# An audio tower on one core: frames in two parts, the entry to the recurrent layers reordered, one wait narrowed

## The diff under test

- Frames: the rows of 3200 columns are loaded as two column parts, the small weight and the columns of biases ahead of them; PE starts the first four groups when the first part is in. ACT does the relu eviction, DVE only the statistics.
- Ahead of the recurrent layers: the tile `dA` is cleared only in the column that the scan needs, `xnp` and `bc` only in part, `drow` not at all; the selector tile `sel` and the sign of `nega` are made before the norm; the matmuls that first write banks LP, Y, Y + 1 come after the projections of group 0; the broadcast of B for round 0 comes ahead of group 1's norm; group 1's norm and its convolution go partly into round 0.
- In `scan_db`, the product that follows a wide scan waits for the scan before that one, the last that reads the bank it writes.

```diff
-            for k in range(CONTEXT):
-                for lo, hi in FRAME_PARTS:
-                    sp.dma_start(frames[k * D_IN + lo:k * D_IN + hi, 0:B * T_IN - k], x_rows[lo:hi, k:B * T_IN])\
-                        .then_inc(frames_in.sem, 16)
             sp.dma_start(tok_ws[:], tok_w).then_inc(frames_in.sem, 16)
             sp.dma_start(cols[:], cols_d).then_inc(frames_in.sem, 16)
+            for part in range(2):
+                for k in range(CONTEXT):
+                    a, z = (0, FRAMES_A) if part == 0 else (FRAMES_A, B * T_IN - k)
+                    for lo, hi in FRAME_PARTS:
+                        sp.dma_start(frames[k * D_IN + lo:k * D_IN + hi, a:z], x_rows[lo:hi, a + k:z + k])\
+                            .then_inc((frames_in, frames_late)[part].sem, 16)
...
-            pe.wait_ge(frames_in.sem, FRAMES_ALL)
-            with pe.Fori(0, G) as g:
-                now = frames[:, bass.ds(g * (GB * T_IN), GB * T_IN)].rearrange("p (b t) -> p b t", b=GB)[:, :, 0:T]
+            for g in range(G):
+                if g == 0:
+                    pe.wait_ge(frames_in.sem, FRAMES_FIRST)
+                if g == G // 2:
+                    pe.wait_ge(frames_late.sem, FRAMES_LATE)
+                now = frames[:, g * (GB * T_IN):(g + 1) * (GB * T_IN)].rearrange("p (b t) -> p b t", b=GB)[:, :, 0:T]
                 nc.tensor.matmul(bank4(g), tok_ws[:], now, start=True, stop=True).then_inc(tok_mm.sem, 1)
...
@@ pe_round
-                            if at == SLOT["conv"][k]:
+                            if at == max(SLOT["conv"][k], 0 if has_post else 1.5):
+                                if k == 0 and not has_post:
+                                    pre_in_x(j + 1, 0)
                                 pre_in_x(j + 1, k + 1)
@@ PE, ahead of the rounds
-            for k in (LP, Y, Y + 1):
-                nc.tensor.matmul(bank(k), ident[:], xgroup(0), start=True, stop=True)
             pre_center(0)
             pre_var(0)
...
             pre_dtproj(0, None)
+            for k in (LP, Y, Y + 1):
+                nc.tensor.matmul(bank(k), ident[:], xgroup(0), start=True, stop=True)
+            scan_b(0, 0, 0)
             pre_center(1)
             pre_var(1)
-            pre_in_x(1, 0)
-            scan_b(0, 0, 0)
             mamba_rounds(pe, pe_round, pe_post)
@@ ACT, start
+            act.wait_ge(frames_in.sem, FRAMES_FIRST)
+            with act.Fori(0, G) as g:
+                act.wait_ge(tok_mm.sem, tok_mm.at(g))
+                nc.scalar.activation(h[:, g, :], ps[:, g, 0:N], ACT.Relu, bias=col("tok_b")).then_inc(tok_y.sem, 1)
@@ ACT, scan_skip
-                    act.wait_ge(p_stat.sem, p_stat.at(0, 1))
+                    act.wait_ge(p_stat.sem, p_stat.at(1, 1))
@@ ACT, ahead of the rounds
-            pre_square(1)
-            pre_rstd(1)
-            pre_affine(1)
-            for n in range(AHEAD):
-                scan_da(0, 0, n)
+            scan_da(0, 0, 0)
             for n in range(C_AHEAD):
                 scan_cb(0, 0, n)
             scan_bb(0, 0, 0)
+            pre_square(1)
+            scan_da(0, 0, 1)
+            pre_rstd(1)
+            scan_da(0, 0, 2)
+            pre_affine(1)
@@ DVE, start
-            dve.wait_ge(frames_in.sem, FRAMES_ALL)
+            dve.wait_ge(frames_in.sem, FRAMES_FIRST)
             with dve.Fori(0, G) as g:
-                dve.wait_ge(tok_mm.sem, tok_mm.at(g))
-                nc.vector.tensor_scalar(h[:, g, :], ps[:, g, 0:N], col("tok_b"), 0.0, ALU.add, ALU.max)\
-                    .then_inc(tok_y.sem, 1)
                 dve.wait_ge(tok_y.sem, tok_y.at(g))
                 nc.vector.bn_stats(bn[:, g, :], h[:, g, :]).then_inc(tok_stats.sem, 1)
@@ DVE, ahead of the rounds
+            dve.wait_ge(late_in.sem, LATE_ALL)
+            nc.vector.tensor_copy(sel[:], selcol[:, 0:STATES].unsqueeze(2).to_broadcast([P, STATES, P]))
+            dve.wait_ge(a_neg.sem, 1)
+            nc.vector.tensor_scalar(nega[:, :, 0:2 * STATES], nega[:, :, 0:2 * STATES], -1.0, None, ALU.mult)\
+                .then_inc(a_neg.sem, 1)
             norms_dve(dve, 1, lambda s: None)
             dve.wait_ge(ns_out.sem, ns_out.at(2 * G - 1))
-            dve.wait_ge(late_in.sem, LATE_ALL)
-            nc.vector.memset(dA[:], 0.0)
-            nc.vector.memset(drow[:], 0.0)
-            nc.vector.memset(bc[:], 0.0)
-            nc.vector.memset(xnp[:], 0.0)
-            nc.vector.tensor_copy(sel[:], selcol[:, 0:STATES].unsqueeze(2).to_broadcast([P, STATES, P]))\
-                .then_inc(sel_made.sem, 1)
-            dve.wait_ge(a_neg.sem, 1)
-            nc.vector.tensor_scalar(nega[:, :, 0:2 * STATES], nega[:, :, 0:2 * STATES], -1.0, None, ALU.mult).then_inc(a_neg.sem, 1)
+            nc.vector.memset(dA.rearrange("p k i (b t) -> p (k i b) t", t=T)[:, :, 0:1], 0.0)
+            nc.vector.memset(xnp[:, :, 0:TAPS - 1], 0.0)
+            nc.vector.memset(bc[0:32, :, :], 0.0).then_inc(sel_made.sem, 1)
@@ DVE, scan_db
-                    dve.wait_ge(s_h.sem, s_h.at(j, 2 * n - 1 + i))
+                    read = n - 2 if n - 1 in PSET else n - 1
+                    dve.wait_ge(s_h.sem, s_h.at(j, 2 * read + 1 + i))
@@ DVE, round and entry
                     scan_h(j, n)
+                    if n == 0 and not has_post:
+                        pre_normalised(j + 1)
...
             pre_dt(0, 0)
-            pre_normalised(1)
             mamba_rounds(dve, dve_round, dve_post)
```

More of the change, by code:

```diff
@@ L497, in audio_tower @@
         pads = xs[:].rearrange("p g n -> p (g n)")[:, 0:PAD_ROWS * ROW_W]
-        pads_made = count("pads_made")
+        frames_late = count("frames_late", 16)
         pad_in = count("pad_in", 16)
@@ L659, in audio_tower @@
         block = ctx.enter_context(nc.Block())
+        FRAMES_A = G // 2 * GB * T_IN
+        FRAMES_FIRST = 16 * (CONTEXT * len(FRAME_PARTS) + 2)
+        FRAMES_LATE = 16 * CONTEXT * len(FRAME_PARTS)
         @block.sync
@@ L689, in _ @@
             sp.dma_start(wo[:], layers_d[0, :, POST_0:LW_ALL]).then_inc(wo_in.sem, 16)
-            sp.wait_ge(pads_made.sem, 2)
+            sp.wait_ge(consts.sem, 3)
             sp.dma_start(s_rows.rearrange("(q p r) w -> p q (r w)", p=P, r=PAD_ROWS),
@@ L732, in audio_tower @@
         PARAM_ALL = 16 * 3
-        FRAMES_ALL = 16 * (CONTEXT * len(FRAME_PARTS) + 2)
         @block.tensor
         def _(pe):
-            pe.wait_ge(frames_in.sem, FRAMES_ALL)
-            with pe.Fori(0, G) as g:
-                now = frames[:, bass.ds(g * (GB * T_IN), GB * T_IN)].rearrange("p (b t) -> p b t", b=GB)[:, :, 0:T]
+            for g in range(G):
[4 more added lines that the diff above has]
+                now = frames[:, g * (GB * T_IN):(g + 1) * (GB * T_IN)].rearrange("p (b t) -> p b t", b=GB)[:, :, 0:T]
                 nc.tensor.matmul(bank4(g), tok_ws[:], now, start=True, stop=True).then_inc(tok_mm.sem, 1)
-            pe.wait_ge(consts.sem, 1)
+            pe.wait_ge(consts.sem, 3)
             pe.wait_ge(param.sem, PARAM_ALL)
@@ L1234, in _ @@
         def _(act):
-            act.wait_ge(consts.sem, 1)
+            act.wait_ge(consts.sem, 3)
             nc.scalar.preload_act_table_set("natural_log_exp_and_others")
+            act.wait_ge(frames_in.sem, FRAMES_FIRST)
+            with act.Fori(0, G) as g:
+                act.wait_ge(tok_mm.sem, tok_mm.at(g))
+                nc.scalar.activation(h[:, g, :], ps[:, g, 0:N], ACT.Relu, bias=col("tok_b")).then_inc(tok_y.sem, 1)
             act.wait_ge(bn_step.sem, 1)
@@ L1778, in _ @@
             nc.vector.memset(xp[:], 0.0)
-            nc.vector.memset(pads, 0.0).then_inc(pads_made.sem, 1)
-            dve.wait_ge(pads_made.sem, 1)
+            nc.vector.memset(pads, 0.0).then_inc(consts.sem, 1)
+            dve.wait_ge(consts.sem, 1)
             nc.vector.memset(pads.rearrange("p (r w) -> p r w", r=PAD_ROWS)[:, :, P:P + 1], 1.0)\
-                .then_inc(pads_made.sem, 1)
+                .then_inc(consts.sem, 1)
             nc.vector.memset(eps_c[:], EPS).then_inc(consts.sem, 1)
-            dve.wait_ge(frames_in.sem, FRAMES_ALL)
+            dve.wait_ge(frames_in.sem, FRAMES_FIRST)
             with dve.Fori(0, G) as g:
-                dve.wait_ge(tok_mm.sem, tok_mm.at(g))
-                nc.vector.tensor_scalar(h[:, g, :], ps[:, g, 0:N], col("tok_b"), 0.0, ALU.add, ALU.max)\
-                    .then_inc(tok_y.sem, 1)
                 dve.wait_ge(tok_y.sem, tok_y.at(g))
```

## What the kernel has to compute

```python
h = tok(x)                      # 5-step context, linear 115 -> 128, relu, batch norm over all tokens: (32, 121, 128)
h = h + attn(layernorm(h))      # three attentions (strided cross, dot, cosine), gated
h = h + ffn(layernorm(h))       # one fp8-quantised matmul
h = h + mamba(layernorm(h))     # 5 layers, below
h = h + moe_block(layernorm(h)) # attention of 8 heads, then top-1 of 8 experts

for d in range(5):              # a layer of mamba
    xin, z = split(ln(x) @ in_w.T)              # 256 channels each
    xc = silu(causal_conv4(xin)); B, C, dt = project(xc); dt = softplus(dt)
    # 16 states for each channel:
    # h_t = exp(dt * A) * h_(t-1) + (dt * xc) * B_t ;  y_t = sum_n C_t[n] * h_t[n]
    x = x + ((y + D * xc) * silu(z)) @ out_w.T
    x = x + mlp(ln(x))
```

## The kernel as it stood

| | |
|---|---|
| median of 3 runs | 3201.9 us |
| the profiled execution's own time | 3208.18 us |
| its span in the profile | 3205.9 us |
| busy share of PE, DVE, ACT, POOL | 86%, 82%, 64%, 62% |
| granted PE clock over the span, of full speed | 0.926 |
| start of the frame DMAs' issue; first matmul | 1.30 us; 29.02 us |
| last of 8 bn_stats ends | 42.94 us |
| u of group 0 ready (L1707, from 494.14, 2.23 long) | 496.4 us |
| DVE idle ahead of u x B (L2072), ended by PE's broadcast (L952) | 41.5 us in 39 waits |
| one round, from one L2092 to the next (1004.70 to 1059.27) | 54.57 us |

### Its profile

One profiled execution on the slowest core, in us unless ns is written; L12 is line 12 of the kernel. 1 busy time (PEld: TensorE's weight loads), 2 busy tenths in 40 slices (PEclk: granted clock), 3 DMA queues, 4 the chain that ended last, 5 costly groups with the idle time before them and its releaser, 6 DMA issues.

```text
span 3205.9 us, 39324 instructions
## 1 busy us (share of the span) xinstructions
PE 2746.6 (86%) x8208; PEld 1341.6 (42%) x8208; DVE 2635.4 (82%) x3741; ACT 2054.8 (64%) x3806; POOL 2000.9 (62%) x918
## 2 busy tenths in 40 slices
PE   4788667999999999999999999999999986999785
PEld 2566432444444443444444444444444432454353
DVE  2655567999999999999999999999999995444355
ACT  2555356777767777777777777767777764555323
POOL 0000006888888888888888888888888894011121
PEclk8877678999999999999999999999999998787697
DMA  9000012333333333333333333333333332000012
GB/s 276 14 0 0 0 40 70 82 82 87 89 88 82 88 81 84 92 92 80 89 79 100 79 90 84 77 89 89 93 78 87 82 85 104 20 7 7 10 41 66
DMA packets 128813, 231.24 MB, mean 72 GB/s; under 512 B 18199, under 2 KB 118764, under 8 KB 128127
## 3 DMA queue, kind: packets, MB, share of 16 engines
q10 hardware_dynamic: 105600, 180.95, 22.4%
q1 hardware_dynamic: 20402, 45.56, 4.6%
q0 software_dynamic: 2752, 4.04, 0.4%
HBM read 201.53 MB, written 29.46 MB: 72 GB/s over the span
## 4 chain that ended last, share of the span: by engine, by line
PE 35%; DVE 28%; issue 21%; ACT 11%; DVEq 1%; DMA 1%; ACTq 1%; POOL 0%; SPq 0%; POOLq 0%
DVE arena L2086 12%; DVE ps L2072 6%; PE ps L961 6%; DVE arena L2079 6%; PE ps L917 4%; ACT arena L1460 2%; PE ps L1118 2%; PE ps L925 2%; PE ps L933 2%; PE ps L952 2%; ACT L1392 2%; PE ps L1189 1%; PE ps L988 1%; PE ps L806 1%; PE ps L798 1%
## 5 line engine op out<-in xcount | busy, mean ns | idle before, releaser
L1740 POOL TENSOR_TENSOR arena<-arena 128x968 f32<-128x968 f32 x640 | 1582.0, 2497 | 160.8 <-DVE arena L2086 154.7
L2086 DVE TENSOR_TENSOR_SCAN arena<-arena,ps 128x484 f32<-128x484 f32 x1120 | 1236.3, 1145 | 0.0
L961 PE MATMUL ps<-arena,ident 128*128 128x484 f32 x2560 | 1137.7, 570 | 0.8 <-POOL arena L1740 0.8
L1460 ACT ACTIVATE arena<-arena,nega 128x480 f32<-128x480 f32 x1280 | 811.9, 685 | 207.3 <-DVE arena L2086 174.8
L2072 DVE TENSOR_TENSOR ps<-arena,ps 128x484 f32<-128x484 f32 x1120 | 682.2, 656 | 44.8 <-PE ps L952 41.5
L961 PEld LDWEIGHTS ps<-arena,ident 128*128 128x128 f32 x2560 | 482.7, 190 | 484.9 <-issue 465.1
L917 PE MATMUL ps<-arena,wk 128*128 128x484 f32 x640 | 290.4, 576 | 5.8 <-ACT arena L1383 5.8
L952 PE MATMUL ps<-arena,sel 128*128 128x484 bf16 x560 | 207.6, 371 | 82.2 <-DVE ps L2072 81.9
L1699 POOL PARTITION_ALL_REDUCE arena<-arena x1 | 0.4, 380 | 393.5 <-DVE arena L2006 393.5
L1764 POOL DMA_INDIRECT s_rows<-arena x32 | 34.3, 1072 | 299.0 <-DVE arena L2259 291.7
L2079 DVE TENSOR_TENSOR_SCAN arena<-arena 128x968 f32<-128x968 f32 x80 | 186.6, 2333 | 0.0
(11 more groups left out here) (333 smaller groups left out, 3868.7 us busy)
## 6 DMA issues: line engine op xcount, KB each, us to landing
arena<-bc_rows ACTq DMA_DIRECT2D x720, 242.0 KB, 3.2
s_rows<-xs SPq DMA_DIRECT2D x1, 17424.0 KB, 49.2
arena<-w_dram SPq DMA_DIRECT2D x2, 2048.0 KB, 10.1
wp<-layers_dram SPq DMA_DIRECT2D x5, 518.0 KB, 3.7
wk_rows<-arena SPq DMA_DIRECT2D x10, 256.0 KB, 2.0
wk<-wk_rows SPq DMA_DIRECT2D x5, 512.0 KB, 4.3
arena<-moe_rows_dram SPq DMA_DIRECT2D x1, 2560.0 KB, 18.0
arena<-s_rows SPq DMA_DIRECT2D x38, 66.0 KB, 1.8
```

The costliest lines, as they stand in the source:

```text
L961: mm = nc.tensor.matmul(bank(Y + i), ident[:], gq[:, n % DB, i, :], start=False, stop=(n == STATES - 1), skip_group_check=True)
L1460: a = nc.scalar.activation(dA[:, n % DB, i, :].rearrange("p (b t) -> p b t", b=GB)[:, :, 1:T], dt[:, par, i, :].rearrange("p (b t) -> p b ...
L1740: nc.gpsimd.tensor_tensor(gq[:, n % DB, :, :], hs[:, n % DB, :, :], cb[:, n % DB:n % DB + 1, :].to_broadcast([P, 2, N]), ALU.mult)\
L2086: nc.vector.tensor_tensor_scan(hs[:, n % DB, i, :], dA[:, n % DB, i, :], bank(DBP + i), 0.0, ALU.mult, ALU.add).then_inc(s_h.sem, 1)
```

## Forecast, written ahead of the run

Waits on the path at the start and entry, and DVE nearly always busy in the rounds, were taken as the bound. Savings of 6, 13 and 9 to 10 us, together 28, gave 3174 us, range 3158 to 3191.

## On the chip

| | before | after |
|---|---|---|
| median | 3204.97 us (6 runs, 3188.87 to 3210.15) | 3168.52 us (6 runs, 3160.31 to 3188.99) |
| span of the profiled execution | 3205.9 us | 3168.8 us |
| granted PE clock over the span | 0.926 | 0.927 |
| busy us of PE, DVE, ACT, POOL | 2746.6, 2635.4, 2054.8, 2000.9 | 2743.5, 2619.3, 2059.8, 1995.5 |

Busy times have hardly moved; what went is waiting. The two traces agree on where. The table gives the starts of six instructions that stand in both, and the end, and from each to the next the time gained; the last two lines lie behind everything that was changed.

The account below looks back on a forecast made before the run.

Parts of the forecast that it names:

- the start: Before the statistics' aggregate: frames in two parts leave about 7.5 us in place of 14, 6 us less (4 to 8).
- the entry to the layers: From the norm's end to the first u x B: memsets, bank matmuls and B's broadcast off the path, 13 us less.
- the rounds: Products behind wide scans in the layers: hiding the wait for the scan's end saves 9 to 10 us in all.
- If that lands when it does now: Start: assumes the last frame still lands as before, at 29.02, leaving about 7.5 us of work to the aggregate.
- the overlap that I had counted on: Start: half of the groups are done before the last frame lands; about 7.5 us remain in place of 14.
- Memsets and bank matmuls: Before the first scan: small memsets 5 us less; bank matmuls behind the first layer input, 4.29 less about 2.
- the 2 that I had put down: Entry: about 2 us taken back from the bank matmuls' 4.29, for products that now run on a cold PE.
- The broadcast of B ahead of group 1: Before the first u x B, which waited 4.97 us for PE: up to 9 us come off.
- I took off 3: Round 0: 3 us taken back from B's gain because group 1's convolution now stands inside that round.
- 80 times: Rounds: some 0.12 us hidden behind a wide scan, counted 80 times, gives 9 to 10 us.
- a danger to the whole term: Rounds: DVE's wait for PE's B broadcast, 41.5 us in all, doubles and takes the third term; time about 3225 us.

## Afterwards

### Why the prediction came out as it did

Forecast were 3174 us, within 3158 to 3191; measured were 3168.52. Behind this stand three terms, of which two were mis-sized, in opposite directions: 6 us for the start, 13 for the entry to the layers, 9 to 10 for the rounds, 28 together. The two traces, before and after, give 16.2, 14.3 and 5.8, which is 36; the medians differ by 36. That the sum came so near is partly luck: the start was put 10 us too low and the rounds 3 to 4 too high.

**The main cause of the 36 us is the start**, with 16 of them, and there a step failed: "If that lands when it does now", the second part of the frames (the five shifted copies of the input) landing at 29 as the whole did. With two column parts PE was released by it at 21.5, 7.5 us earlier. With the start alone put back, the aggregate of the batch statistics, which needs all groups, stood at 42.86 us, and in four traces with the new start at 26.75 to 27.62. Apart by its pieces: small loads ahead of the frames 1.0 us, eviction by ACT instead of DVE 4.1 (from the first matmul to the aggregate 10.07 in place of 14.13), the column parts 10.5. In these 10.5 there is the overlap that I had counted on (four groups are through when the last frame lands, and 5.2 us remain from there; I had reckoned 7.5, with four cold matmuls, but the second four groups took 3.52 us on PE and the first four 5.90), and a faster transfer that I had not: the frames took 188.8 us of the DMA engines' time instead of 265.9, and their last packet ended at 20.3 instead of 26.2. I took the bytes as given and the rate with them; but the rate went with the order of the packets. When each shift's left and right part were loaded in turn, the same packets took 247.3 and ended at 24.9. Why the order does it stays open.

One thing the variants of the load have in common. The 23 rows of a shift are loaded as 16 and 7, and the DMA records have 16.0 frame packets in flight from 8 to 10 us and 7.0 from 16 to 18, in all variants; the fall to 7 comes between 12 and 13 us with the changed order and between 13 and 16 with the others. No run here splits the rows in another way. The Trainium skill says in DMA: Bandwidth & Descriptors, section Why a DMA increments its semaphore by 16 and not by 1, that a load runs on the largest number of engines up to 16 that divides its rows; the records agree.

**The entry** was sized nearly right: 13 forecast. Memsets and bank matmuls (those that first write banks LP, Y and Y + 1) off the path: the first product of the layer's norm starts 1.4 after the norm's last product begins, in place of 11.6, which is 10.2 less. The products that now run on a cold PE took back more than the 2 that I had put down: that one took 1.98 instead of 0.97, the next one 1.98 instead of 1.08, and the convolution 9.72 instead of 8.46: 3.2. The granted clock over the first two was 0.50 of 2.4 GHz, its lower level, where it had been 1.00 (the upper) behind the bank matmuls, and over the convolution 0.69 instead of 0.80. The broadcast of B ahead of group 1: from the end of dt to the first u x B it takes 2.4 us in place of 11.7, 9.3 less (forecast: up to 9). For the convolution that moved into round 0 I took off 3; it shows as a wait of 1.69 for PE, and from the first u x B to the first gate product (which multiplies a group's output by its gate, once a round) it took 2.0 us longer than before, and 3.9 to 4.5 in five other traces with the new entry. With the entry alone put back, it took 115.4 us from the norm's last product to the gate product of the first group, against 98.7 to 101.2.

**The rounds** gave 6 instead of 9 to 10. The local price was right: the product that follows a wide scan starts 2.07 after the scan's start, not 2.19, and with the old wait alone put back it was 2.18 again, and the rounds took 6.0 us more. The failed step is "80 times": I multiplied it by both wide scans of a round. Behind the first one, DVE runs into two broadcasts of PE (states 7 and 10) that do not come sooner, as PE works through its own row without a gap from 1.3 us behind the round's gate product on, until it waits for ACT up to 15.6, before and after the change alike; state 10 starts 23.2 to 23.3 us after the gate product in 32 rounds of each of eight traces. With the narrowed wait behind the first wide scan alone, a round took 54.55 us, as with none (54.56); with both 54.42. So 40 of the 80 count, at about 0.14 each, and the first wave of saved time ends in a longer wait. The prediction had named that wait, as a danger to the whole term, doubled; it grew from 0.97 to about 1.06 per round, the product of state 7 came a few hundredths late, and half of the term was gone.

Here a wait for the end of the engine's own preceding instruction costs 0.12 us (2.19 against 2.07 from scan to product). The Trainium skill, VectorE: DVE Perf Modes, section The DRAIN you can't avoid, says of semaphores in a row of copies on VectorE that "the semaphore costs nothing extra here", and also "A next op that is not held starts earlier". The traces bear out the second sentence, as without the wait the product starts 0.07 us ahead of the scan's reported end (2.07 against 2.14). They do not bear out the first for this pair, and the measurement decides.

Whole times agree less well. The kernels with one part put back lie at 0.9948 to 0.9978 of the kernel before, 7 to 17 us below it, where the terms of the traces would put those with the old start, the old entry and the old wait some 20, 22 and 30 us below; for the start and the wait the intervals (up to 17 and up to 16 us) do not reach that. Much of the scatter goes with the clock: the 31 runs of the kernel before lie within 4 us of a straight line of time against mean granted clock, from 3184.65 us at 0.934 to 3221.14 at 0.919, about 23 us for each 0.01. Measured from that line, at equal clock, the changed kernel's six runs lie 28 us lower in the mean (25 to 30), the one with the old start 11 lower, frames in one part 14, the old entry 17, the old wait 20. So putting back costs 17, 13, 11 and 8 us, near the 15.6, 10.5, 14 to 17 and 6 of the traces; the start is the largest either way. But start, entry and wait add up to 36 of these, and the whole gain at equal clock is 28. The 8 us between stay open: the changed kernel was run at another time than these, and of the kernel before only one execution was traced, which lies 5 us above the line. The sizes of the terms rest on the traces, where the same stretch came out the same to a few tenths in several executions, except the new start (26.75 to 27.62) and the way from the first u x B to the first gate product (64.59 to 67.06). For the gain of the whole, the runs bear 28 to 36 us and no finer number.

### What to carry to other kernels

Splitting a load in column parts does two things: it lets the first half be worked on, and it changes in which order the source is read; time the transfer itself in both orders before counting on its old landing time. A saving inside a loop counts only if no engine stands between it and the next fixed wait of the same turn: look one wait further along the turn, and price each place by itself. In an entry or prologue, read which engine releases the first instruction of the main loop; here the place of one broadcast in PE's list was worth 9 us. And before two whole times are compared, look at their mean granted clocks: here 0.01 of it goes with 23 us, more than most of the terms.

### What the runs showed of the hardware that was not expected

The order of the frames' DMA packets changed the rate of others too: the matrices' packets of 8704 bytes, in part on their way at the same time, took 0.67 to 0.80 us each (median, four traces) with the new order and 1.05 to 1.22 with the others.

The blocks between the start and the layers, which the change hardly touches (it moves the selector and a sign there), take another time in each execution: from the aggregate to the norm's last product 412.0 to 428.8 us in eight traces. Windows of 60 us (busy us and count of PE, PE's loads, DVE, ACT, POOL; granted clock; DMA share; GB/s), first of the changed kernel, then of that with frames in one part:

```profile
60.00:120.00 60.00, 47.70 (x221) 33.26 (x220) 39.86 (x128) 34.34 (x105) 0.00 (x0) 0.91 0.27 108
```

```profile
60.00:120.00 60.00, 47.24 (x195) 35.33 (x194) 27.58 (x85) 30.38 (x99) 0.00 (x0) 0.71 0.38 152
```

Over the same 60 us, with PE busy for 47.7 and 47.2, the mean granted clock was 0.91 of 2.4 GHz in one and 0.71 in the other (a mixture of the two levels, 1.2 and 2.4), and 221 matmuls were done against 195. PE had been busy for 31.0 us of the 60 before in the first, for 22.2 in the second; but that does not decide it, for with the old entry put back it had been busy for 31.2 and got 0.73, and in the kernel before for 18.0 and got 0.89. This scatter is as large as the whole term of the start, and so runs of one kernel lie 40 us apart: the kernel with the old entry put back took 3158.96 us at a mean clock of 0.937 and 3200.38 at 0.919. Why one execution gets the one clock and the next the other, these runs don't show.
